# Other orders for VectorE and TensorE around the shared and the routed stage of a mixture-of-experts block

### What does this kernel compute?

```python
# x: (128, 32, 256) f32, 4096 tokens of D = 256
scores = softmax(xt @ gate_w.T)                 # 8 experts
top_w, top_idx = top_k(scores, 2)
for e in range(8):                              # routed part, inner width 176
    h = silu(xt @ w1[e].T) * (xt @ w3[e].T)
    y = y + dense_w[:, e:e + 1] * (h @ w2[e].T)
z = silu(xt @ sw1.T) * (xt @ sw3.T) @ sw2.T     # shared part, inner width 352
x = x + (y + z)
x = x + ffn_fp8(H + delta)                      # second block: adapters, then a gelu-gated fp8 FFN
```

### What does the change do?

VectorE's list in the shared stage is put in another order: `hidden_mul` and `hidden_lo` of chunk 1 stand ahead of other steps in groups 1, 3 and 4, and each `routed_weight_lo` from 1 on has another place. On TensorE, the six down products of chunk 2 for tiles 0 and 1 of the last early group move behind the first up products of the routed part, the first transposes wait for `h_ready` and stand one chunk earlier, and the first parts of the next shared up product are laid one step earlier at the tail. The last tile (pair 35 has only one) uses bank 1 in place of bank 0.

```diff
+def tile_bank(i, j):
+    return 1 if i == PAIRS - 1 else j
...
+            def add_shared_half(i, h, done):
+                dve.wait_ge(s("z_done"), done)
+                rows = xres[:, bass.ds(i * GT + 2 * h, 2), :].rearrange("p a b -> p (a b)")
+                dve.tensor_tensor(rows, rows, bank[6 + h][:, :], ALU.add).then_inc(s("z_added"), 1)
...
             hidden_lo(0, 1)
-            routed_weight_lo(1)
             nearest(r3[:, :, :])
...
+            hidden_mul(1, 1)
             link(dve.tensor_tensor(r1[:, :, :], r3[:, :, :], oh1[:, :, :], ALU.mult))
-            hidden_mul(1, 1)
             link(dve.tensor_tensor(r3[:, :, :], r3[:, :, :], oh2[:, :, :], ALU.mult))
+            hidden_lo(1, 1)
             dve.tensor_reduce(s3[:, 0, :], r1[:, :, :], AX.X, ALU.add)
-            hidden_lo(1, 1)
...
             shared_x_lo(3)
+            routed_weight_lo(1)
             routed_weight_lo(2)
...
+            hidden_mul(3, 1)
             one_hot_places(28, 40)
-            hidden_mul(3, 1)
-            one_hot_places(40, 52)
             hidden_lo(3, 1)
             shared_x_lo(4)
+            one_hot_places(40, 52)
...
+            hidden_mul(4, 1)
             one_hot_lanes(FIRST_LANES, FIRST_LANES + 9)
-            hidden_mul(4, 1)
+            hidden_lo(4, 1)
             shared_x_lo(5)
-            hidden_lo(4, 1)
...
             routed_weight_lo(3)
+            routed_weight_lo(4)
...
-            routed_weight_lo(4)
+            routed_weight_lo(5)
             hidden_mul(5, 1)
-            routed_weight_lo(5)
+            routed_weight_lo(6)
             hidden_lo(5, 1)
             hidden_mul(5, 2)
-            routed_weight_lo(6)
+            routed_weight_lo(7)
             hidden_lo(5, 2)
-            routed_weight_lo(7)
...
             routed_x_lo(0, 0)
-            add_shared(EARLY - 1)
+            add_shared_half(EARLY - 1, 1, EARLY * 2 - 1)
             routed_x_lo(1, 1)
             link(dve.tensor_scalar(hr[:, 2, :], ident[:, 0:P], 0.0, None, ALU.mult))
             routed_mul(0)
+            add_shared_half(EARLY - 1, 0, EARLY * 2)
             shared_x_lo(EARLY)
...
-                if not first:
+                if first:
+                    pe.wait_ge(s("h_ready"), EARLY * 3 - 1 + k)
+                else:
                     pe.wait_ge(s("xr_split"), i - 1)
...
-            shared_down(EARLY - 1, chunks=range(2))
+            shared_down(EARLY - 1, chunks=[0])
             routed_T(0, 0, True)
-            shared_down(EARLY - 1, chunks=[2])
+            shared_down(EARLY - 1, chunks=[1])
+            shared_down(EARLY - 1, chunks=[2], tiles=range(2, GT))
             routed_T(1, 1, True)
...
                     routed_T(n + 1, (n + 1) % 2)
+                if n == 1:
+                    shared_down(EARLY - 1, chunks=[2], tiles=range(2))
+                    pe.wait_ge(s("z_added"), EARLY * 2 - 1)
                 routed_hT(n - 1, n == 1)
                 routed_up(n, n % 2, experts[n])
...
+                if n == PAIRS - 1:
+                    shared_up(EARLY, parts=[0])
                 routed_down(n - 1, (n - 1) % 2, experts[n - 1], n <= 2)
             routed_hT(PAIRS - 1)
-            shared_up(EARLY, parts=[0])
+            shared_up(EARLY, parts=[1])
             routed_down(PAIRS - 1, 1, experts[PAIRS - 1])
...
-            shared_up(EARLY, parts=range(1, 6))
+            shared_up(EARLY, parts=range(2, 6))
```

More of the change, by code:

```diff
@@ L597, in routed_silu @@
                     act.wait_ge(s("up_done"), 2 * i + j + 1)
-                    act.activation(silr[:, j, :], bank[j][:, 0:INNER], ACT.Silu).then_inc(s("silr_ready"), 1)
+                    act.activation(silr[:, j, :], bank[tile_bank(i, j)][:, 0:INNER], ACT.Silu).then_inc(s("silr_ready"), 1)
             def routed_h_hi(i):
@@ L805, in hidden_lo @@
                                   ALU.subtract).then_inc(s("hs_split"), 1)
+            def add_shared_half(i, h, done):
+                dve.wait_ge(s("z_done"), done)
+                rows = xres[:, bass.ds(i * GT + 2 * h, 2), :].rearrange("p a b -> p (a b)")
+                dve.tensor_tensor(rows, rows, bank[6 + h][:, :], ALU.add).then_inc(s("z_added"), 1)
             def add_shared(i, halves=range(2)):
                 for h in halves:
-                    dve.wait_ge(s("z_done"), i * 2 + h + 1)
-                    rows = xres[:, bass.ds(i * GT + 2 * h, 2), :].rearrange("p a b -> p (a b)")
-                    dve.tensor_tensor(rows, rows, bank[6 + h][:, :], ALU.add).then_inc(s("z_added"), 1)
+                    add_shared_half(i, h, i * 2 + h + 1)
             def routed_weight_lo(i):
@@ L997, in routed_mul @@
                     dve.wait_ge(s("silr_ready"), 2 * i + j + 1)
-                    dve.tensor_tensor(hr[:, j, :], silr[:, j, 0:P], bank[j][:, INNER:INNER + P], ALU.mult)
-                    dve.tensor_tensor(hr[:, 2, j * LO_AT:j * LO_AT + REST], silr[:, j, P:INNER], bank[j][:, INNER + P:2 * INNER],
+                    dve.tensor_tensor(hr[:, j, :], silr[:, j, 0:P], bank[tile_bank(i, j)][:, INNER:INNER + P], ALU.mult)
+                    dve.tensor_tensor(hr[:, 2, j * LO_AT:j * LO_AT + REST], silr[:, j, P:INNER], bank[tile_bank(i, j)][:, INNER + P:2 * INNER],
                                       ALU.mult).then_inc(s("hr_ready"), 1)
@@ L1290, in shared_up, with shared_down @@
                     ins.then_inc(s("u_done" if factor else "g_done"), 1)
-            def shared_down(i, buffers=hidden_s, first=False, chunks=range(3)):
+            def shared_down(i, buffers=hidden_s, first=False, chunks=range(3), tiles=range(GT)):
                 _, _, hsh, hsl = buffers
@@ L1298, in shared_down @@
                     pe.wait_ge(s("hs_split"), i * 3 + c + 1)
-                    for j in range(GT):
+                    for j in tiles:
                         ins = three(bank[6 + j // 2][:, (j % 2) * D:(j % 2 + 1) * D],
@@ L1356, in routed_up @@
                                   for w in (w13h, w13l))
-                        ins = three(bank[j][:, 0:SHARED], xgh[:, k, x_at], xgl[:, k, x_at], wh, wl, c == 0, c == KC - 1)
+                        ins = three(bank[tile_bank(i, j)][:, 0:SHARED], xgh[:, k, x_at], xgl[:, k, x_at], wh, wl, c == 0, c == KC - 1)
                     ins.then_inc(s("up_done"), 1)
```

### What did one profiled run look like?

The page is one execution under the profiler, slowest core; times in us unless marked ns, Lnnn a source line. Parts: engine busy times, 40 slices in busy tenths (PEclk is TensorE's granted clock), DMA queues, the critical chain, the costliest instruction groups (busy, mean ns, idle before and its releaser), DMA issues.

```text
span 416.9 us, 8684 instructions
## 1 busy us (share of the span) xinstructions
PE 406.6 (98%) x2947; PEld 335.3 (80%) x2947; DVE 317.1 (76%) x733; ACT 249.3 (60%) x552; POOL 195.7 (47%) x194
## 2 busy tenths in 40 slices
PE   8999999999999999999999999999999999999996
PEld 5568788888899999999999998884675766757664
DVE  6997999997976766765765654859789797797955
ACT  3996566475355565565565554338466584675855
POOL 4410079901754554454454104646566586675020
PEclk9999999999999999999999999999999999999999
DMA  8999200000365555556555522221132233322122
GB/s 250 371 389 354 85 0 2 1 2 6 98 199 161 165 157 160 163 163 155 173 163 151 132 77 88 83 71 53 50 102 88 64 114 102 90 88 64 51 77 76
DMA packets 37290, 50.44 MB, mean 121 GB/s; under 512 B 4504, under 2 KB 30496, under 8 KB 37248
## 3 DMA queue, kind: packets, MB, share of 16 engines
q1 hardware_dynamic: 29904, 31.76, 22.4%
q0 software_dynamic: 6480, 17.70, 16.2%
q10 hardware_dynamic: 864, 0.43, 0.4%
HBM read 32.18 MB, written 17.69 MB: 120 GB/s over the span
## 4 chain that ended last, share of the span: by engine, by line
PE 74%; DVE 17%; ACT 6%; issue 2%; DMA 1%; DVEq 0%; ACTq 0%
PE bank L1181 16%; PE bank L1183 16%; PE bank L1182 16%; PE bank L1456 8%; DVE ga L1055 5%; PE bank L1345 4%; PE bank L1471 3%; PE bank L1383 2%; PE bank L1384 2%; PE bank L1365 2%; ACT xtr L484 2%; PE bank L1422 1%; DVE hsl L804 1%; ACT xtT L498 1%; DVE hsf L797 1%
## 5 line engine op out<-in xcount | busy, mean ns | idle before, releaser
L418 POOL DMA_INDIRECT xg<-kept,perm x71 | 68.8, 969 | 81.5 <-PE bank L1345 50.1
L1456 PE MATMUL bank<-h,wg 128*128 128x512 fp8e4 x256 | 65.2, 379 | 1.4 <-ACT ff L664 1.4
L425 POOL DMA_INDIRECT ga<-slots_out,slot x32 | 33.6, 1051 | 37.2 <-SPq L357 21.3
L1005 DVE TENSOR_TENSOR hrl<-bank,hrh 128x256 fp32r<-128x256 f32 (+1 forms) x36 | 15.2, 421 | 45.0 <-ACT hrh L603 45.0
L1181 PE MATMUL bank<-w13h,xgl 128*128 x142 | 48.8, 344 | 0.2 <-issue 0.2
L1183 PE MATMUL bank<-w13h,xgh 128*128 x142 | 45.8, 322 | 0.0
L1182 PE MATMUL bank<-w13l,xgh 128*128 x142 | 45.7, 322 | 0.0
L662 ACT ACTIVATE gel<-bank 128x512 bf16<-128x512 f32 x64 | 38.7, 605 | 10.0 <-DVE actb L1099 6.8
L407 POOL TENSOR_SCALAR places<-cst,placef 128x72 f16<-128x72 f32 x28 | 27.9, 1015 | 33.0 <-DVE placef L892 33.0
L425 POOL DMA_INDIRECT gb<-slots_out,slot x32 | 37.9, 1184 | 9.7 <-issue 9.7
L1456 PEld LDWEIGHTS bank<-h,wg 128*128 128x128 fp8e4 x256 | 24.2, 98 | 21.3 <-ACT ff L664 4.5
(11 more groups left out here) (199 smaller groups left out, 1169.8 us busy)
## 6 DMA issues: line engine op xcount, KB each, us to landing
slots_out<-yr SPq DMA_DIRECT2D x35, 256.0 KB, 2.1
xres<-in_x SPq DMA_DIRECT2D x7, 512.0 KB, 9.2
kept<-xtr SPq DMA_DIRECT2D x7, 512.0 KB, 8.7
out_x<-fin SPq DMA_DIRECT2D x6, 512.0 KB, 2.9
w13raw<-in_rw SPq DMA_DIRECT2D x8, 352.0 KB, 5.5
w2raw<-in_rw SPq DMA_DIRECT2D x8, 256.0 KB, 6.6
wgst<-in_wgate SPq DMA_DIRECT2D x16, 128.0 KB, 2.6
xg<-kept,perm POOLq DMA_INDIRECT x71
```

Source lines behind the costliest of these rows:

```text
L418: pool.indirect_dma_start(out=xg[i % GATHERS][:, j, :], out_offset=None, in_=kept, in_offset=bass.IndirectOffsetOnAxis(perm[:, 2 * i + j:2 ...
L425: pool.indirect_dma_start(out=buf[:, g % 2, j, :], out_offset=None, in_=slots_out, in_offset=bass.IndirectOffsetOnAxis(slot[:, k, g * GT + ...
L1456: ins = pe.matmul(bank[bk][:, :], wg8[:, kk, half, c * P:(c + 1) * P], h8[:, k, kk, :], start=(kk == 0), stop=(kk == KC - 1))
```

### What were the times without the change?

| what | value |
|---|---|
| median of 3 runs | 417.98 us |
| the profiled execution, its span | 418.74 us, 416.9 us |
| TensorE busy, granted clock | 98%, 0.999 |
| VectorE, ScalarE, GpSimd busy | 76%, 60%, 47% |
| VectorE busy from 55 to 65, 65 to 75, 75 to 85, 85 to 95 us | 9.06, 8.79, 10.00, 9.90 of 10 us |
| back-to-back products of 256 columns, start to start (78.82 to 78.93) | 0.11 to 0.12 us |
| back-to-back up products of the routed part, start to start (247.63 to 247.79) | 0.16 us |
| one shared up part of six products (249.74 to 251.22) | 1.48 us |
| one `routed_weight_lo` on VectorE (39.55 to 40.95) | 1.40 us |

### Faster or slower?

The edit hardly moved the run time (-0.33%).

The changed kernel takes 416.84 us (median of 19 runs, 416.01 to 417.76) against 418.00 us before: the ratio is 0.9967, interval 0.9958 to 0.9975, a third of a per cent faster. Taken again later it gave 417.15 us against 418.38 us, ratio 0.9969 (0.9957 to 0.9980). The profiled execution took 417.62 us with a span of 415.8 us.

What follows compares the result with a forecast made beforehand. TensorE, busy for 98% of the span at full granted clock, was taken to bound the kernel. Shared-stage stops, head (0.7 us) and tail (0.35 us) summed to 2.5 us: 418.0 - 2.5 = 415.5 us, range 414.3 to 416.7.

Steps and rivals of the forecast that it cites:

- seven short stops: TensorE standing still between two products: four in the shared stage, two at the routed head, one at the tail; 2.5 us together.
- The likeliest case: Whole kernel faster by over 0.5%, given a chance of 0.66.
- The shared stage: 1.45 us forecast: Four stops waiting for VectorE close: 0.5 us at the ranks; 0.4, 0.25 and 0.3 us at second chunks of down products.
- nothing of which I expect back later: Whole kernel: all 2.5 us won at the closed stops stays won, with none handed back further on.
- VectorE's fullness from 75 to 95 us: Shared stage: VectorE is full there, which may shave the 2.5 us gain; no size of its own given.
- The head: 0.7 us forecast: Start of routed stage: kept-back shared products and earlier transposes and split cover TensorE's stops at 112.08 and 115.09; 0.7 us.
- The fear of the prediction: Routed head: the first three gathers, issued 1.25 us apart, land after the pulled-forward transposes; could give back 1 us.
- the last tiles' later store: The last tiles are stored later, which delays the combination; could give back 1 us.
- The tail: 0.35 us forecast: End of routed stage: the last but one down product's wait for its low half is covered by shared products; 0.35 us.

### Why was the prediction half right?

**What decided the outcome.** VectorE's new order and TensorE's new order closed seven short stops of TensorE, as forecast (the prediction says six and lists seven), and the kernel was faster for that: 416.84 us after 418.00 us. But the forecast was 2.5 us and the gain is 1.2 to 1.4 us, because VectorE is nearly full and its pieces did not come sooner by as much as TensorE did. Time was handed back at three places: 0.42 us at a new stop in group 2 of the shared stage, 0.65 us in the list stage (64 small products ahead of the routed stage) and 0.48 us at the first routed pairs. In the traces, counted from the first up product of the shared stage to the first transposes of the second block, the gain is 1.56 us: 0.62 in the shared stage, 0.46 at the head, 0.48 at the tail. The likeliest case was to be over 0.5% faster; it is 0.33% faster. The ratio times 417.98 us is 416.6 us, just inside the range of 414.3 to 416.7; the median itself, 416.84 us, is just above it. That the range reaches this far is luck: the sum that it was built on is 1 us too large.

**The shared stage: 1.45 us forecast, 0.62 us measured.** The step that each of four stops would close was right and even a little small: 0.49 us at the ranks (the products that rank the tokens), 0.48, 0.36 and 0.32 us at the second chunks of the down products of groups 1, 3 and 4, together 1.65 us, each chunk with the late product behind the stop counted in. What failed is the step "nothing of which I expect back later". The prediction named VectorE's fullness from 75 to 95 us as a thing that might shave the gain, and took nothing off for it. Two things came back.
- A new stop of 0.42 us in group 2. The weight split of 1.40 us (the low half of one expert's weights), taken out from ahead of the ranks, was put ahead of group 2's hidden values, and VectorE had little room there. With that split alone put back in its old place the ranks' stop of 0.48 us returned, group 2's went, and the product behind the lists came only 0.24 us later.
- The list stage. TensorE's instruction stream passes one wait and its product in 0.125 us, 64 times, about 8.4 us, and can only begin when two pieces of VectorE are there: group 4's second hidden low half and group 5's low token half. The change put the hidden one ahead of the token one, which closed the stop in group 4, but both still stood behind 1.27 us of work on the lists' one-hot lanes. So the second of the two came only 0.14 us sooner (counted 63.34 us after 63.48), while TensorE was 1.27 us sooner at the lists. The low token half ended at 92.54 us, the first list wait was passed at 92.60, and the first list of 24 products took 1.59 us in place of 0.98. With both low halves put ahead of those lanes, the token one first, and nothing else changed, the second of them came 1.22 us sooner, the first list took 0.95 us again, and the product behind the lists came 0.73 us sooner; that kernel took 415.44 us. This shows the cause. The Trainium skill ("TensorE: Matmul & The Clock Gate", opening table) gives TensorE an instruction queue of 64 entries, and ("Advanced Engine Details and Errata", Sequencer Loop) says that the sequencer reads the next instruction and pushes an engine instruction into a queue, where it waits for its semaphore. The traces agree in kind: the first list wait was passed 1.75 us ahead of the first list product in the changed kernel and 2.67 us ahead with the sooner start. In the first case the engine ran 17 products at 0.03 us and had to take the last seven at the stream's 0.125 us; in the second it ran all 24 at 0.03 us. How many entries the queue has, no run here shows.

With VectorE's order in the shared stage alone, the rest as before, the product behind the lists came 0.61 us sooner than in the old kernel, as with the whole change, and the kernel took 417.47 us.

**The head: 0.7 us forecast, 0.46 us measured.** Up to the first hidden transposes of the routed stage it gave 0.94 us, more than forecast. With VectorE's order in the shared stage alone, 0.22 us of the 0.46 us was there already. Then 0.48 us went in two pairs, since VectorE did the add of a shared half and the low half of group 6's tokens (114.24 to 115.98 us) ahead of pair 0's low halves, which came only 0.62 us sooner than in the old kernel. The step that failed is again that nothing comes back. With that token half moved behind pair 1's products, pair 2 started 0.51 us sooner; but a weight load that waits for that half then went out 2.44 us later, and that kernel took 417.49 us, no less than the changed one. The fear of the prediction, that the gathers would land after the transposes, did not come true: at 110.56 us they run without a stop. Nor did the last tiles' later store cost anything that shows: counted, the span ends 1.63 us sooner.

**The tail: 0.35 us forecast, 0.48 us measured.** In the old kernel the last but one down product came 0.53 us after the product before it. Now a shared product stands there and follows after 0.16 us. This step was right in kind; the size misses the slower step behind the stop (about 0.10 us).

**What stays open.** The routed pairs come every 3.89 us in the traces of the old kernel, of the changed one (twice) and of that with the split put back, and every 3.86 us in the four others. That is 0.8 us over the stage. In the trace of the kernel with both low halves ahead of the lanes it makes up the rest of the 1.56 us by which the second block comes sooner than in the changed kernel, beside the 0.73 us of the list stage. So its 415.44 us (four runs) is not all owed to the new order. What sets this pace was not found, and whether it goes with the kernel or with the execution neither, as all but one kernel have a single trace.

### What carries over to other kernels?

When TensorE is 98% busy, the stops that are left are short, and each has a low half or a small piece of VectorE behind it; on a full VectorE every piece moved forward pushes another back, so before summing closed stops, follow the pieces that were pushed to their own readers. The stage of 64 tiny products with a wait each was paced by the instruction stream, not by the engine: what let the stream enter it early (0.73 us) was worth more than the stop just ahead of it (0.32 us). And ask of every piece that is put off which transfer waits for it: 1.2 us of VectorE's work, moved by 1.75 and by 2.44 us, held back a load and through it TensorE by 0.85 and by 2.7 us.

### What did the runs show of the hardware that was not expected?

The waits of the list stage are passed every 0.125 us in all eight traces, also while the engine is busy with other products: 64 products that take 0.03 us each cost over 8 us of the stream. The exceptions are single gaps of up to 0.24 us, three or four of them in a row in the three traces in which the stream was furthest ahead of the engine (the old kernel and the two with both low halves ahead of the lanes).

The first 20 us differ from execution to execution. Windows of the kernel before and of the changed one (stretch, length, busy us of TensorE, its weight load, VectorE, ScalarE and GpSimd, granted clock, DMA share, GB/s):

```profile
10.00:20.00 10.00, 9.55 (x200) 6.30 (x208) 9.73 (x9) 9.51 (x24) 4.43 (x5) 1.00 1.08 372
```

```profile
10.00:20.00 10.00, 9.70 (x175) 6.61 (x176) 9.73 (x9) 9.19 (x23) 4.62 (x8) 0.76 1.08 375
```

In the changed kernel's profile the clock was granted at 0.5, the lower of its two levels (1.2 GHz), from 8.0 to 14.9 us, and the first shared up product came 0.51 us later than before. Over all eight profiles it came between 28.24 and 29.36 us: at 29.19 to 29.36 in the four with such a stretch of 6.8 us at the lower clock, at 28.24 to 28.74 in the four without it or with a shorter one (3.4 us). That is as much as many of the gains spoken of here; only positions counted from it could be compared.
